# One layer of a language-model tower on one core: ScalarE's function tables named by the program

## What was changed

Three lines are added on ScalarE: a set with Ln and Exp is named at the start, a set with sigmoid and tanh at the head of P.v, and the first again at the end of P.lg. Nothing else differs.

```diff
@@ -332,6 +332,7 @@
         @block.scalar
         def _(act):
             A = nc.scalar
+            A.preload_act_table_set("natural_log_exp_and_others")
             act.wait_ge(s["zeroed"], 2)
             act.wait_ge(s["consts_in"], 16 * (len(CONSTS) + 1))
 
@@ -367,6 +368,7 @@
                     act.wait_ge(s["r_ps"], n)
                     A.copy(r, ps[:, 2, :])
                 elif step == "P.v":
+                    A.preload_act_table_set("sigmoid_and_others")
                     act.wait_ge(s["v_ps"], n)
                     A.copy(flat(v), ps[:, 3, :]).then_inc(s["v_ok"], 1)
                 elif step == "P.lv":
```

## The computation

```
h  = table[tokens] + bias;  x = layernorm(h)
xx = shift(x) - x;  xr, xw, xk, xv, xa, xg = x + xx * x_r ...
r, k, v = xr @ Wr, xk @ Wk, xv @ Wv
w  = -softplus(-(w0 + tanh(xw @ w1) @ w2)) - 0.5      # decay = exp(-exp(w))
v  = v + (v_first - v) * sigmoid(v0 + xv @ v1 @ v2)
a  = sigmoid(a0 + xa @ a1 @ a2);  g = sigmoid(xg @ g1) @ g2
kk = k * k_k / norm(k * k_k);  k = k * (1 + (a - 1) * k_a)
S  = S * decay + (S @ -kk) (kk * a)^T + v k^T;  y = S @ r     # one step per token
out = (groupnorm(y) + (r . k . r_k) v) * g @ Wo
h  = h + out;  h = h + expert(layernorm(h))
```

## The kernel as it stood

| what | value |
|---|---|
| median of three runs | 607.51 us (605.13 to 608.09) |
| profiled execution: span from the first to the last instruction | 605.3 us |
| PE busy | 478.3 us, 79% |
| PE weight loads | 352.0 us, 58% |
| VectorE (DVE) busy | 288.4 us, 48% |
| ScalarE (ACT) busy | 274.3 us, 45%, 467 instructions |
| GpSimd (POOL) busy | 157.1 us, 26% |
| mean granted TensorE clock | 0.838 of full speed |

### Profiler output for the unedited kernel

How to read it: one execution, slowest core, us unless ns; L and a number is a source line. 1 busy time by engine, 2 the same in 40 slices (tenths; PEclk the granted TensorE clock), 3 DMA queues, 4 the chain that set the end, 5 groups by cost and what they waited for, 6 DMA issues and landing times.

```text
span 605.3 us, 23440 instructions
## 1 busy us (share of the span) xinstructions
PE 478.3 (79%) x10547; PEld 352.0 (58%) x10548; DVE 288.4 (48%) x657; ACT 274.3 (45%) x467; POOL 157.1 (26%) x141
## 2 busy tenths in 40 slices
PE   0069999799799799799799897763938799999900
PEld 0046687587587587587587576552514376676600
DVE  3138695665565575665575554234264122222213
ACT  1276966935835936935833833021400233333300
POOL 6503423223223223313241331101017000000054
PEclk9996999879779889879779878775955599999965
DMA  7900000000000000000000000002952121211135
GB/s 191 319 0 2 4 4 4 3 3 5 3 4 3 3 4 3 4 3 4 4 3 4 3 3 5 4 3 80 402 231 104 52 62 61 66 64 61 44 112 174
DMA packets 20806, 31.97 MB, mean 53 GB/s; under 512 B 3952, under 2 KB 16362, under 8 KB 20586
## 3 DMA queue, kind: packets, MB, share of 16 engines
q1 hardware_dynamic: 18378, 24.25, 11.6%
q0 software_dynamic: 2336, 6.30, 3.4%
HBM read 20.32 MB, written 10.22 MB: 50 GB/s over the span
## 4 chain that ended last, share of the span: by engine, by line
PE 64%; ACT 15%; POOL 8%; DVE 7%; issue 4%; DMA 2%; POOLq 0%; DVEq 0%; ACTq 0%
PE ps L1194 7%; PE ps L1211 7%; PE ps L808 5%; PE ps L820 3%; PE ps L815 3%; PE ps L914 2%; POOL arena L275 2%; POOL sorted_x L322 2%; PE ps L982 2%; POOL arena L328 2%; PE ps L867 2%; PE ps L1202 2%; PE ps L875 2%; ACT L412 2%; ACT L410 2%
## 5 line engine op out<-in xcount | busy, mean ns | idle before, releaser
L1194 PE MATMUL ps<-arena 128*128 x92 | 46.2, 627 | 0.3 <-issue 0.3
L328 POOL DMA_INDIRECT arena<-sorted_o,arena x16 | 15.7, 978 | 112.4 <-DMA sorted_o<-arena 107.8
L838 PE MATMUL ps<-arena 128*128 128x128 f32 x32 | 6.9, 354 | 48.0 <-ACT arena L349 26.6
L1211 PE MATMUL ps<-arena 128*128 x184 | 43.6, 380 | 0.8 <-ACT arena L475 0.8
L521 DVE SCALAR_TENSOR_TENSOR arena<-arena 128x256 f32<-128x256 f32 x96 | 41.0, 477 | 4.6 <-PE ps L855 3.9
L766 DVE TENSOR_TENSOR arena<-ps,arena 128x512 f32<-128x512 f32 x23 | 15.9, 692 | 49.6 <-PE ps L1194 49.6
L808 PE MATMUL ps<-arena 128*128 128x256 f32 x128 | 34.6, 418 | 2.6 <-DVE arena L521 2.6
L1211 PEld LDWEIGHTS ps<-arena 128*128 128x128 f32 x184 | 33.2, 190 | 5.0 <-issue 1.5
L815 PE MATMUL ps<-arena 128*128 128x256 f32 x128 | 35.3, 423 | 1.0 <-ACT arena L445 0.8
L467 ACT COPY arena<-ps 128x256 f32<-128x256 f32 x23 | 8.6, 373 | 59.8 <-PE ps L1183 59.7
L838 PEld LDWEIGHTS ps<-arena 128*128 128x128 f32 x32 | 4.6, 179 | 50.6 <-issue 50.6
(11 more groups left out here) (270 smaller groups left out, 1213.7 us busy)
## 6 DMA issues: line engine op xcount, KB each, us to landing
arena<-W SPq DMA_DIRECT2D x16, 512.0 KB, 9.9
sorted_x<-arena SPq DMA_DIRECT2D x1, 2944.0 KB, 15.0
arena<-sorted_x SPq DMA_DIRECT2D x23, 128.0 KB, 2.0
sorted_o<-arena SPq DMA_DIRECT2D x23, 128.0 KB, 1.7
arena<-b SPq DMA_DIRECT2D x1, 2048.0 KB, 19.8
out<-arena SPq DMA_DIRECT2D x16, 128.0 KB, 2.5
arena<-W SPq DMA_DIRECT2D x4, 256.0 KB
arena<-consts SPq DMA_DIRECT2D x4, 64.0 KB, 2.0
```

The lines of the kernel that those rows point to most:

```text
L328: pool.indirect_dma_start(out=back[:, t, :], out_offset=None, in_=sorted_o[:, :], in_offset=bass.IndirectOffsetOnAxis(ap=place[:, t:t + 1] ...
L1194: last = mm(ps[:, 2 + b, :], x_sT[b][:, p, :], W1_sb[:, bass.ds(e * (2 * HID) + p * HID, HID)], start=p == 0, stop=p == 1)
L1211: last = mm(ps[:, 6 + b, 0:C], hT[b][:, m, :], W2_sb[:, bass.ds(e * (HC * C) + m * C, C)], start=m == 0, stop=m == HC - 1)
```

## A guess before measuring

PE was taken to wait 3.33 us per steady turn for ScalarE's chain of loads, its clock falling behind that gap. Start -3.85, -1.5 and -1.0, turns 1 to 5 -38.5, turn 6 -5.1, last slab -2.6: together -52.5, forecast 555, range 545 to 574.

## On the chip

The edit saved 7.9% of the run time.

The changed kernel takes 560.95 us (median; 557.04 to 570.01) against 607.8 before: ratio 0.921, 95% interval 0.917 to 0.925, some 48 us. A run more than 1.5% above the fastest of its kernel counts as slow, and all ratios here leave such runs out, while medians and ranges are of all runs. The profiled execution spans 560.4 us. The forecast was 555, range 545 to 574.

The account below looks back on a forecast made before the run.

Parts of the forecast that it names:

- The slack of 0.5 us: Steady turn: low v's copy would end some 0.5 us before PE needs it, after 0.14 us of semaphore.
- the 3.85 us reckoned: ScalarE's chain to low v loses four table loads and gains one, so it ends 3.85 us earlier.
- The 1.5 us for the clock: Start: part of the slow matmuls behind the second slab's F.xT should run fast, -1.5 us, between 0 and -3.6.
- The wait of 0.98 us: PE's wait at the third slab's F.xT, expected to go: -1.0 us.
- the 38.0 assumed: Length in us taken for each of turns 1 to 5 at full clock; five make 190.0, -38.5 us.
- rival 2: The gap before F.xT goes but the clock still falls, only waits are won: 581 us, chance 0.10.
- a clock of 1.00 from the first turn through the fifth: Predicted sign: granted clock 1.00 in these turns, L820 at 1.1 us in all, turns of 37 to 39.5 us.
- the bound of 39.5 us for a turn: Upper bound of a warm turn, with all of the first turn's pauses and VectorE's 0.6 us.
- The gap of 2.6 us: PE's gap in turn 6, expected to go, part of that turn's -5.1 us.
- the 2.5 us that I had booked: Turn 6: gain taken from the clock, of the 4 us that 9.9 us of slow clock cost.
- rival 1: VectorE becomes the bound, three more products stretched, 3 us per turn: 570 us, chance 0.12.
- Rivals 3 and 4: Rival 3: loads placed as before, 607.5 us, chance 0.04. Rival 4: named loads come on top, 616.5 us, chance 0.04.

Follow-up runs that it names:

- e3: Changed kernel with three more table loads at P.v, 24 in all, on ScalarE's chain to low v: 612.9 us, ratio 1.002 to the kernel before.
- e4: Kernel before, all loads kept, with six unused 128x512 products on PE ahead of F.xT in turns 1 to 5: 595.2 us, ratio 0.978.
- e5: Kernel before, all loads kept, with three unused 128x512 products on PE ahead of F.xT in turns 1 to 5: 591.5 us, ratio 0.969.
- e1: Changed kernel with F.rstd's two table loads put back, 16 loads more: 560.96 us, ratio 0.925 to the kernel before.
- e6: Changed kernel with the sigmoid set's load moved from the head of P.v to the head of P.lwa: 564.8 us, ratio 0.922 to the kernel before.
- e2: Changed kernel with one more table load at P.v, 8 in all: 569.6 us, ratio 0.935 to the kernel before.
- e7: Changed kernel with the last two products of VectorE's P.key moved behind the mask of Q.X3: 565.4 us, ratio 0.923 to the kernel before.
- e10: Changed kernel with P.key's last two products moved behind Q.X3's mask and unused PE products in late waits: 562.9 us, ratio 0.917 to the kernel before.

## Looking back

### Why the prediction was right, and where its terms were off

The mechanism is the one forecast: four loads for one on the chain to low v, the gap goes, PE is what is late next, the clock mostly holds. e3 shows the chain, e4 and e5 the clock, e1 and e6 that the loads taken as free are free in a steady turn. The slack of 0.5 us was read rightly: low v is out at 187.66, 0.64 us ahead of the end of PE's P.lwa, where it came 3.19 us behind it (250.35 to 247.16), which makes 3.83 of the 3.85 us reckoned, and e2's load of 1.28 us left a pause of 0.79. The sizes, from the spans of the two profiled runs:

| stretch | predicted | measured |
|---|---|---|
| start to the end of P.lwa before the first turn (73.91 to 70.73) | -5.4 | -3.2 |
| first turn (37.32 to 37.94) | -1.0 | +0.6 |
| turns 1 to 5 (227.8 to 192.0) | -38.5 | -35.7 |
| from there to the end of the last slab (78.9 to 73.7) | -7.7 | -5.2 |
| expert stage (187.4 to 186.0) | 0 | -1.4 |
| sum | -52.5 | -44.9 |

*The start.* The second slab's F.xT came 3.4 us earlier (45.91 to 42.51), near the 3.85. The 1.5 us for the clock did not come: PE was faster, but the chain of what ended last goes through GpSimd there, and its first product takes 3.36 us (the median of that line is 1.28) while VectorE works on 128x512 products; that the one stretches the other was not tested:

```profile
46.79 3.36 POOL arena L293
50.15 0.07 issue
50.21 1.27 POOL arena L295
```

*First turn.* The wait of 0.98 us went. In its place came a pause of 1.28 us at L1055 (0.91 at the same matmuls before), and behind it the clock fell for some 3 us.

*Turns 1 to 5.* Four were better than the 38.0 assumed, at 37.2 to 37.65; the pauses that I took over from the first turn are smaller. One was 4.2 us worse, by the clock. I had given that no place in the forecast, only rival 2 in which it always falls; of the signs named, a clock of 1.00 from the first turn through the fifth is the one that failed, and with it the bound of 39.5 us for a turn. Also, 0.75 of the 228.5 us were Q.X2 of turn 6 and no part of turn 5, which ended at 339.0.

*The end.* The gap of 2.6 us went and O.red lost its two loads, 2.6 us more; together that is as much as the whole 5.2. The clock did not hold: 0.79 over these 73.7 us (0.75 before), where PE waits for VectorE before most steps of the last recurrence:

```profile
334.80 0.75 PE L941 MATMUL ps<-arena 32*32 32x32 f32 x64 [1.00 <-DVE arena L612]
```

Of the 2.5 us that I had booked for it nothing is left in the sum. The 1.4 us of the expert stage, in which nothing was changed, were not followed up. So the terms that were too large are those that let the clock hold; the waits came out nearly as reckoned, and the range was wide enough for the rest.

*The rivals.* VectorE (rival 1) is as close as reckoned: T3 waits for L633 by 0.31 to 0.48 us in three turns, 0.6 was the bound. The chain that ended last passes through it in two of the five turns (L551, L524); yet e7, which takes the wait at T3 away, gains nothing. Rivals 3 and 4 fell with the count of loads: 20 and not 67 or 84.

*The drain.* By the Trainium skill's page "ScalarE: Activation LUTs" (What ACT_TABLE_LOAD costs), 1.38 us more would have followed the load at P.v. The trace does not agree: 185.52 + 1.283 is 186.80, and L373 begins at 186.82; in e1 two loads follow each other at 1.29 us.

### What to carry to other kernels

A load of a function table counts only where the engine behind it is awaited: find the chain that starts the next stage, name the sets so that functions which alternate on it share one, and put the loads that stay where ScalarE waits anyhow. Before summing such waits, lay the granted clock beside them: in the five steady turns here TensorE's slow stretches cost more than the waiting did, 19 us against 16.65. A forecast that rests on the clock holding should give the case that it falls once a chance and a price of its own.

### What the runs showed of the hardware that was not expected

A pause much shorter than the gap can be followed by a slow stretch: 0.48 and 0.34 us within two us in the changed kernel, 0.41 and 0.60 in e2, both at T3 of the same turn and both followed by some 10 us at 1.2 GHz, while the next turn of the changed kernel, with 0.48 us there, and all of e2's pauses of 0.79 us before F.xT kept 2.4 GHz. It does not take a pair. T3 of the second turn in e6, in e10 and in e1, each with one pause:

```profile
155.30 0.75 PE L977 MATMUL ps<-arena 32*32 32x32 f32 x64 [0.66 <-DVE arena L633]
```

```profile
158.43 0.25 PE L993 MATMUL ps<-arena 32*32 32x32 f32 x5 [0.48 <-issue]
```

```profile
157.54 0.75 PE L979 MATMUL ps<-arena 32*32 32x32 f32 x64 [0.48 <-DVE arena L635]
```

Behind the first two the clock fell, for some 6.8 us each; behind the third it stayed at 2.4 GHz. Neither the length of the pause nor what ended it decides alone; what does stays open. It may be why runs of one kernel lie 5 us apart, a turn with such a stretch being some 3 to 5 us longer; that was not shown run by run.

A table load took 1283 ns in every run, whatever set it named and whatever had been there; two in a row took 2.57 us, and three more on the chain to low v cost the whole gain.
